# One shift per batch makes the exponentiated scores symmetric: half of the blocks computed, tiles aggregated untransposed, the mask turned as packed bytes

**Profiler page.** One profiled execution on the slowest core, in us unless ns is written; L12 is line 12 of the kernel. 1 busy time (PEld: TensorE's weight loads), 2 busy tenths in 40 slices (PEclk: granted clock), 3 DMA queues, 4 the chain that ended last, 5 costly groups with the idle time before them and its releaser, 6 DMA issues.

```text
span 294.8 us, 6240 instructions
## 1 busy us (share of the span) xinstructions
PE 277.5 (94%) x2017; PEld 256.4 (87%) x2017; DVE 235.1 (80%) x558; ACT 183.5 (62%) x349; POOL 146.0 (50%) x143
## 2 busy tenths in 40 slices
PE   7187999999999999999999999999999999999982
PEld 7157899999999999999999999999999999999972
DVE  3759888887998789887998789887998789677750
ACT  1316796449754796459755796568755696565450
POOL 3813775249541785349642684339633693452000
PEclk9859999999999999999999999999999999999997
DMA  5992039150731729250642619250641835010101
GB/s 160 416 336 84 3 92 381 65 181 0 258 135 43 278 71 370 92 178 0 229 162 48 272 49 368 117 178 0 207 184 42 287 138 180 0 38 0 38 0 42
DMA packets 26083, 42.19 MB, mean 143 GB/s; under 512 B 1488, under 2 KB 17872, under 8 KB 26064
## 3 DMA queue, kind: packets, MB, share of 16 engines
q1 hardware_dynamic: 26064, 41.95, 40.7%
HBM read 37.75 MB, written 4.19 MB: 142 GB/s over the span
## 4 chain that ended last, share of the span: by engine, by line
PE 90%; DVE 4%; issue 1%; POOL 1%; DMA 1%; ACT 1%; DVEq 0%; SPq 0%; ACTq 0%; POOLq 0%
PE agg L328 39%; PE scores L303 30%; PE pT L319 19%; PE turn L292 2%; DVE h_sb L533 1%; DMA x_in<-in_x 1%; POOL rstd L244 1%; ACT probT L377 1%; DVE h_sb L536 0%; DVE masked L474 0%; DVE leaky L463 0%; PE pT L292 0%; DVE stats L441 0%; ACT haT_hi L398 0%; DVE hT_lo L454 0%
## 5 line engine op out<-in xcount | busy, mean ns | idle before, releaser
L226 POOL TENSOR_SCALAR mask<-adj_sb 128x1024 bf16<-128x1024 uint32 x64 | 110.7, 1730 | 63.4 <-DVE neg_max L474 60.1
L328 PEld LDWEIGHTS agg<-h_sb,probT 128*128 128x128 f32 x1024 | 123.9, 192 | 7.2 <-issue 1.0
L328 PE MATMUL agg<-h_sb,probT 128*128 128x128 f32 x1024 | 124.8, 275 | 1.0 <-ACT probT L377 1.0
L377 ACT COPY probT<-pT 128x512 f32<-128x512 f32 x128 | 68.8, 592 | 75.9 <-PE pT L319 75.9
L474 DVE CUSTOM_DVE_ANT_0 masked<-mask,scores 128x1024 f32<-128x1024 bf16 x64 | 78.0, 1219 | 35.8 <-PE scores L303 24.2
L382 ACT ACTIVATE prob<-leaky,bias 128x1024 f32<-128x1024 f32 x64 | 74.6, 1166 | 6.2 <-DVE leaky L463 6.1
L463 DVE SCALAR_TENSOR_TENSOR leaky<-masked 128x1024 f32<-128x1024 f32 x64 | 77.9, 1217 | 0.0
L319 PE MATMUL pT<-ident,prob 128*128 128x128 f32 x512 | 66.4, 273 | 1.6 <-ACT prob L382 1.6
L319 PEld LDWEIGHTS pT<-ident,prob 128*128 128x128 f32 x512 | 58.1, 141 | 2.4 <-ACT prob L382 2.3
L303 PE MATMUL scores<-hT_hi,haT_lo 128*128 128x512 f32 x128 | 57.4, 448 | 1.0 <-DVE haT_lo L456 0.9
L303 PE MATMUL scores<-hT_hi,haT_hi 128*128 128x512 f32 x128 | 51.8, 404 | 0.0
(11 more groups left out here) (38 smaller groups left out, 126.7 us busy)
## 6 DMA issues: line engine op xcount, KB each, us to landing
adj_sb<-in_adj SPq DMA_DIRECT2D x32, 1024.0 KB, 6.7
out<-o_sb SPq DMA_DIRECT2D x16, 256.0 KB, 4.0
x_in<-in_x SPq DMA_DIRECT2D x7, 512.0 KB, 3.8
x_in<-in_x SPq DMA_DIRECT2D x2, 256.0 KB, 3.1
a_col<-in_L_gnn_a SPq DMA_DIRECT2D x4, 0.5 KB, 2.3
```

What stands on the lines that cost most here:

```text
L226: eng.tensor_scalar(mask[:, k % MASK_SLOTS], adj_sb[:, k // 2 % ADJ_SLOTS, k % 2].bitcast(U32), -BIG, BIG, ALU.mult, ALU.add).then_inc(mas ...
L328: ins = eng.matmul(agg[:, :], probT[:, b * P:(b + 1) * P], h_sb[:, slot, b], start=(b == 0), stop=(b == T - 1))
L377: nc.scalar.copy(probT[:, j * HALF:(j + 1) * HALF], pT[:, j]).then_inc(probT_ready, 1)
```

**Starting point.**

- median of 3 runs: 295.82 us (295.22 to 296.38)
- span of the profiled execution (its own time): 294.8 us, 6240 instructions
- TensorE (PE) busy: 277.5 us, 94%
- VectorE (DVE) busy: 235.1 us, 80%
- ScalarE (ACT) busy: 183.5 us, 62%
- GpSimd (POOL) busy: 146.0 us, 50%
- moved by DMA: 42.19 MB, mean 143 GB/s
- granted TensorE clock, mean: 0.978

**Reference program.**

```python
h = jnp.maximum(_layernorm(x, axis=-1), 0.0)
...
s = jnp.einsum('bid,bjd->bij', hidden * a, hidden)    # for a0, a1, a2, a3
return jax.nn.leaky_relu(s, LEAKY_SLOPE)              # slope 0.2
...
alpha = jnp.where(adj == 1, e0, NEG_INF)              # adj == 2, 3, 4: e1, e2, e3
alpha = jax.nn.softmax(alpha, axis=-1)
return jnp.matmul(alpha, hidden)
...
x = x + _L0_gnn_ref(h, adj, ...)
```

**Change tried.** With one shift for a whole batch, E = exp(leaky(s) - shift) is a symmetric matrix: row tile t computes only columns from its diagonal block on, in one or two pieces of at most 512 columns (12 a batch, 4,608 columns of 8,192), and the blocks left of the diagonal are turned from the tiles above. ScalarE computes max(-0.8 s, 0), VectorE adds it to s and keeps the maximum; the exponential is taken nine steps later, when the batch's maximum has gone through TensorE to all partitions. GpSimd packs `adj` + 64 as bytes, four tile columns to a 32-bit word; TensorE turns these words in 16 blocks a batch through the PSUM tile `left`, and ScalarE copies them to SBUF. P = (byte - 64) * E is formed on VectorE in a right part (from E) and a left part (from the turned blocks in `left`), with columns of P as rows of the transposed probabilities, so that TensorE aggregates tiles without a transposition: each of a step's eight matmuls adds to another of eight PSUM accumulators, kept for the batch. A column of ones behind `h` gives the row sums. A small multiple of the sum of all rows is added for rows without neighbours. GpSimd scales and adds `x`. VectorE looks for codes other than 0 and 1 in the turned bytes. The loop over the batches is unrolled: 64 steps and a lag of 11. The general path is written anew. The core of the diff, with added lines only:

```diff
--- before.py
+++ after.py
...
+    EXP_LAG, P_LAG, LAG = 9, 10, 11
...
+    W8_SLOTS = 12
...
+    WIDTH = [N - P * t for t in range(T)]
+    PIECES = [((0, WIDTH[t] // 2, 0), (WIDTH[t] // 2, WIDTH[t], 1)) if WIDTH[t] > HALF else ((0, WIDTH[t], t % 2),)
+              for t in range(T)]
...
+        scores = ps("scores", [P, 2, HALF])
+        left = ps("left", [P, N])
+        acc = ps("acc", [P, 3, HALF])
...
+                def pack(g):
+                    slot = g // 2 % ADJ_SLOTS
+                    eng.wait_ge(adj_loaded[slot], 16 * (g // 2 // ADJ_SLOTS + 1))
+                    if g >= W8_SLOTS:
+                        eng.wait_ge(codes_turned, 2 * ((g - W8_SLOTS) // T) + 2)
+                    eng.tensor_scalar(w8[:, g % W8_SLOTS].rearrange("p (q w e) -> p q e w", q=2, e=4),
+                                      adj_sb[:, slot, g % 2].rearrange("p (q e w) -> p q e w", q=2, e=4).bitcast(U32),
+                                      1.0, float(ZERO), ALU.mult, ALU.add).then_inc(packed, 1)
...
+                def sum_rows(c):
+                    rows = h_sb[:, c % HS]
+                    eng.wait_ge(h_ready, (c + 1) * T)
+                    eng.tensor_tensor(hs4[:, :, :], rows[:, 0:4, 0:D + 1], rows[:, 4:8, 0:D + 1], ALU.add).then_inc(halved, 1)
+                    eng.wait_ge(halved, 2 * c + 1)
+                    eng.tensor_tensor(hs2[:, :, :], hs4[:, 0:2], hs4[:, 2:4], ALU.add).then_inc(halved, 1)
+                    eng.wait_ge(halved, 2 * c + 2)
+                    if c:
+                        eng.wait_ge(seed_summed, c)
+                    eng.tensor_tensor(hs1[:, :], hs2[:, 0], hs2[:, 1], ALU.add).then_inc(summed, 1)
...
+                def add_seed(b):
+                    eng.wait_ge(evicted, 3 * b + 3)
+                    eng.wait_ge(seed_ready, b + 1)
+                    eng.tensor_tensor(agg_sb[:, :, 0:D + 1], agg_sb[:, :, 0:D + 1],
+                                      seed[:, b % 4, :].unsqueeze(1).to_broadcast([P, T, D + 1]), ALU.add).then_inc(seeded, 1)
+                def finish(b):
+                    eng.wait_ge(inv_ready, b + 1)
+                    if b:
+                        eng.wait_ge(stored, 16 * b)
+                    eng.tensor_tensor(o_sb[:, :, :], agg_sb[:, :, 0:D],
+                                      inv[:, b, :].unsqueeze(2).to_broadcast([P, T, D]), ALU.mult).then_inc(scaled, 1)
+                    eng.wait_ge(scaled, b + 1)
+                    eng.tensor_tensor(o_sb[:, :, :], o_sb[:, :, :], x_sb[:, b % XS], ALU.add).then_inc(o_ready, 1)
...
+                def score_tile(g):
+                    c, t = g // T, g % T
                     rows = slice(t * P, (t + 1) * P)
+                    if t == 0:
+                        eng.wait_ge(lo_ready, 2 * c + 1)
+                    for i, lo, hi, bank in pieces(g):
+                        if t == 0 and hi == N:
+                            eng.wait_ge(lo_ready, 2 * c + 2)
+                        if before[i] is not None:
+                            eng.wait_ge(leaky_ready, before[i] + 1)
+                        cols = slice(t * P + lo, t * P + hi)
+                        for n, (lhs, rhs) in enumerate(((haT_lo, hT_hi), (haT_hi, hT_lo), (haT_hi, hT_hi))):
+                            ins = eng.matmul(scores[:, bank, 0:hi - lo], lhs[:, c % 2, rows], rhs[:, c % 2, cols],
                                             start=(n == 0), stop=(n == 2))
+                        ins.then_inc(scores_ready, 1)
...
+                def turn_left(n):
+                    b, t = n // T, n % T
+                    eng.wait_ge(e_ready, n)
+                    if t > 1 or b:
+                        eng.wait_ge(p_ready, parts_to(n - 1))
+                    eng.wait_ge(codes_ready, 2 * b + (1 if t == 1 else 3 if t == T - 1 and b < B - 1 else 2))
+                    for i in range(t):
+                        ins = eng.transpose(left[:, i * P:(i + 1) * P], e_tile(b * T + i)[:, (t - i) * P:(t - i + 1) * P],
+                                            ident[:, :])
+                    ins.then_inc(left_ready, 1)
+                def turn_codes(s, b, q):
+                    eng.wait_ge(packed, (b + 1) * T)
+                    if s - P_LAG >= 0:
+                        eng.wait_ge(p_ready, parts_to(s - P_LAG))
+                    for i in range(T):
+                        ins = eng.transpose(left[:, i * P:(i + 1) * P],
+                                            w8[:, (b * T + i) % W8_SLOTS, q * HALF:(q + 1) * HALF].bitcast(F32), ident[:, :])
+                    ins.then_inc(codes_turned, 1)
+                def add_block(n, i):
+                    return eng.matmul(acc_block(i), pm[:, n % PS, i * P:(i + 1) * P], h_sb[:, n // T % HS, n % T, 0:D + 1],
+                                      start=(n % T == 0 and i % PER_BANK == 0), stop=(n % T == T - 1), skip_group_check=True)
...
+                def aggregate(n):
+                    b = n // T
+                    eng.wait_ge(p_ready, parts_to(n))
+                    for i in range(T):
+                        if n % T == 0 and i % PER_BANK == 0 and b:
+                            eng.wait_ge(evicted, 3 * (b - 1) + i // PER_BANK + 1)
+                        ins = add_block(n, i)
+                        if n % T == T - 1 and i in (2, 5):
+                            ins.then_inc(acc_ready, 1)
+                    ins.then_inc(agg_done, 1)
...
+                for s in range(LAST):
+                    if s < G:
+                        score_tile(s)
+                    if P_LAG <= s < G + P_LAG and (s - P_LAG) % T:
+                        turn_left(s - P_LAG)
+                    if LAG <= s < LAST - 2:
+                        aggregate(s - LAG)
+                    elif s == LAST - 1:
+                        aggregate_last()
+                    if s == 2:
+                        spread_a()
+                    if s % T == 0 and T <= s <= G:
+                        spread_max(s, s // T - 1)
+                        turn_codes(s, s // T - 1, 0)
+                    if s % T == 3 and s >= T and s < G + T:
+                        turn_codes(s, s // T - 1, 1)
+                    if s in turn_at:
+                        turn_h(s, *turn_at[s])
+                    if s in seed_at:
+                        for c in seed_at[s]:
+                            sum_seed(s, c)
...
+                def below_zero(g):
+                    for i, lo, hi, bank in pieces(g):
+                        eng.wait_ge(scores_ready, i + 1)
+                        if i >= RS:
+                            eng.wait_ge(leaky_ready, i - RS + 1)
+                        nc.scalar.activation(below[:, i % RS, 0:hi - lo], scores[:, bank, 0:hi - lo], ACT.Relu,
+                                             scale=SLOPE - 1.0).then_inc(below_ready, 1)
+                def exponential(n):
+                    eng.wait_ge(neg_shift_ready, n // T + 1)
+                    nc.scalar.activation(e_tile(n), e_tile(n), ACT.Exp, bias=neg_shift[:, n // T:n // T + 1]).then_inc(e_ready, 1)
+                def keep_codes(b, q):
+                    eng.wait_ge(codes_turned, 2 * b + q + 1)
+                    if b:
+                        eng.wait_ge(p_ready, parts_to((b - 1) * T + q * HT + HT - 1))
+                        eng.wait_ge(odd_ready, 2 * (b - 1) + q + 2)
+                    nc.scalar.copy(w_t[:, q], left[:, :]).then_inc(codes_ready, 1)
...
+                def leaky_scores(g):
+                    b, t = g // T, g % T
+                    if t < 2:
+                        if b >= 3:
+                            eng.wait_ge(left_ready, turned_to((b - 3) * T + T - 1))
+                    elif b >= 2:
+                        eng.wait_ge(left_ready, turned_to((b - 2) * T + T - 1))
+                    for i, lo, hi, bank in pieces(g):
+                        eng.wait_ge(below_ready, i + 1)
+                        eng.tensor_tensor_reduce(e_tile(g)[:, lo:hi], scores[:, bank, 0:hi - lo], below[:, i % RS, 0:hi - lo],
+                                                 1.0, -3.0e38, ALU.add, ALU.max,
+                                                 row_max[:, b % 2, i % PER_BATCH:i % PER_BATCH + 1]).then_inc(leaky_ready, 1)
...
+                def right_part(n):
+                    b, t = n // T, n % T
+                    eng.wait_ge(e_ready, n + 1)
+                    eng.wait_ge(codes_ready, 2 * b + t // HT + 1)
+                    if n >= PS:
+                        eng.wait_ge(agg_done, n - PS + 1)
+                    eng.scalar_tensor_tensor(pm[:, n % PS, t * P:N], codes(n)[:, t * P:N], float(ZERO), e_tile(n),
+                                             op0=ALU.subtract, op1=ALU.mult).then_inc(p_ready, 1)
+                def left_part(n):
+                    t = n % T
+                    eng.wait_ge(left_ready, turned_to(n))
+                    eng.scalar_tensor_tensor(pm[:, n % PS, 0:t * P], codes(n)[:, 0:t * P], float(ZERO), left[:, 0:t * P],
```

(211 more changed lines are left out.)

727 lines of the change are left out of this document (415 added, 312 removed).

**Estimate beforehand.** TensorE bounded the kernel before; after, TensorE and VectorE, tied by hand-offs, were to take about 30 us a batch. Start 14, fill 18, full steps 201, steps without scores 25 and end 6 us gave 264 us, range 245 to 287.

**Outcome.** Change in run time: +4.4%.

The changed kernel takes 308.87 us (306.91 to 309.84) against 296.1 us: 1.044 times as long, 95% interval 1.039 to 1.048. It is slower by 13 us where 32 us less were forecast. The profiled execution spans 308.1 us. A few executions of a kernel run over 1.5% longer than its fastest, and a kernel's time is given as the median of the others.

The account below looks back on a forecast made before the run.

Parts of the forecast that it names:

- VectorE priced without GpSimd: VectorE's batch: leaky about 7 us, masked product 9.8, look at codes 2.4, splits, statistics and small operations some 6; 25 us.
- The fill: Before the first aggregation: 14 us until scores start, then 11 steps bound by packing at 1.73 us, about 18 us.
- Hand-offs: Codes turn in the PSUM bank that the left parts use: twice a batch engines follow each other, 2 us each allowed.
- TensorE: TensorE's work per batch, turning h included: about 26.5 us against 34.5; alone it would end near 230 us.
- The rival: Byte-strided packing on GpSimd at twice 1.73 us: 38 us a batch, kernel about 316 us; slower by over 0.5%: 0.08.
- from the first to the last aggregation: 53 full steps at 3.8 us, 201 us, and 11 steps without scores at 2.3 us, 25 us; 226 us forecast.
- the tail: After the last aggregation: the last outputs and the flag, 6 us.

**Why the prediction was wrong.**

**The main cause.** While GpSimd reads SBUF, a VectorE operation with two operands in SBUF stands still if GpSimd was first. VectorE had such operations before: the leaky one reads `masked` twice, 77.9 us in all. The right products of mask and E and the looks at the codes are no more, 71.0 and 22.1 us with some 27 us of blocking in them. New is that GpSimd reads for longer, busy for 194.5 us against 146.0, and that VectorE often comes second. With GpSimd's large operations replaced by writes of constants, busy for 213.6 us in all, and one more buffer for x, the kernel took 291.88 us; with the buffer alone it took 310.24 us. With five buffers writes of the same length took 295.98 us against 308.87. Blocking is therefore worth 18 us by the one pair and 13 us by the other, as much as the 13 us by which the change is slower, or more. Without it the change would be about even, 0.987 and 1.000 times the kernel before; with shorter writes it took 282.78 us, 0.956 times. These runs leave out the mask, the division and the sum with x, so they are no kernels to use.

**The step that failed: VectorE priced without GpSimd.** The prediction took 1.22 us per 1,024 elements from the leaky operation before and called VectorE's load 25 us a batch. As work that was right: without GpSimd's reads VectorE is busy 24.05 us in a batch of 30.2. In the changed kernel it is busy 28.45 us of 33.86, 4.4 us of them blocked (3.6 and 3.4 us in the next two batches). Of the 25 us, the 6 us for splits, statistics and small operations stand in none of the rows that the prediction names. The profile before showed hardly any of it in VectorE's own durations, since GpSimd was the one that waited there. Its mask operations in the trace of the kernel before (min/median/max ns), and one of them beside the leaky operation that was ahead of it:

```profile
L226 POOL TENSOR_SCALAR mask<-adj_sb x64: 1044/2015/2113, 9.4 to 266.0; 128x1024 bf16<-128x1024 uint32 x64
```

```profile
98.89 1.22 DVE L463 SCALAR_TENSOR_TENSOR leaky<-masked 128x1024 f32<-128x1024 f32 x1
```

```profile
99.00 2.01 POOL L226 TENSOR_SCALAR mask<-adj_sb 128x1024 bf16<-128x1024 uint32 x1
```

A spread of 1044 to 2113 ns in one shape was the sign. Of the 64 mask operations 45 began while a leaky operation ran, and each of them ended 0.90 to 0.91 us after it; the other 19 took 1.04 to 1.05 us. That stayed off the path, as GpSimd was busy for half of the time, and in steady state TensorE for all of it. Seven times VectorE came second, with the operation on 128x1 ahead of the leaky one: it took 0.38 us or more instead of 0.16.

The Trainium skill ("SBUF — State Buffer", section "Who interferes with whom") states that a VectorE instruction with two SBUF inputs contends with a GpSimd instruction that reads SBUF, not with one that only writes, and that the order of issue decides who blocks. The traces agree: 896 columns took 1553 ns on average with reads and 1068 ns with writes, and before the change the leaky operation, issued first, kept its 1.22 us while the mask operation beside it took 2.01.

**The fill.** The prediction gave 18 us to eleven steps without aggregation, bound by packing. They take 37 us, from the first scores at 14.7 us to 51.8. Packing was no bound: the shortest took 1.32 us a tile, not 1.73, which was the mean of a mask operation that often waited; and eight tiles at 1.73 us are 13.8 us, so 4 of the 18 us had no source. In these steps scores, ScalarE's part and VectorE's part follow each other through two PSUM banks, and the preparation of the second batch stands in the same queues. The longest waits in the fill of the changed kernel (us in total, times, longest):

```profile
ACT below L641 <- PE scores L495: 14.7, 13, 2.5
POOL neg_mean L380 <- DVE mv L740: 12.2, 3, 6.9
PEld scores L495 <- DVE row_max L759: 5.9, 7, 1.6
PEld turn L459 <- ACT h_sb L626: 5.8, 2, 3.7
```

How much of this the low clock costs isn't shown: with TensorE products added that nothing needs, it rose from 0.70 to 0.91 and the kernel took 311.33 us, but these products took 17.7 us of TensorE themselves. The whole delay isn't a loss: with a fixed shift, unturned codes and a lag of 3 the kernel took 289.15 us, and 297.05 us with a lag of 11. The cause of the fill's length stays open: the runs show the waits, and without GpSimd's reads the first aggregation comes at 46.4 us instead of 51.8, but what would bring it to the forecast 32 wasn't tried.

**Hand-offs.** Two stalls of 2 us a batch were allowed for the codes' way through the PSUM tile that they share with the left parts. VectorE's idle time in the steady batch is 33.86 - 28.45 = 5.4 us, so waits of that size are there. But with the codes not turned, the work of that on TensorE and ScalarE gone too, the kernel took 297.05 us, 1.5 us less a batch: by that figure the codes' part is smaller than the 4 us allowed. The products were blocked 6 us longer in that run, so the part can be larger than 1.5 us; the rest of the idle time the runs don't divide.

**TensorE.** 26.5 us a batch were forecast against 34.5, and it is busy 27.88 us. This part nearly held, though turning `h`, about 2 us a batch in the 34.5, was put at about 1 in the 26.5; the engine just no longer sets the end.

**The rival.** The way to a slower kernel that the prediction named was a byte-strided packing at twice its time. Packing took 1.32 us at least, against 1.04 us for the mask operation, so 1.27 times and not twice; its mean is lower only because it waited less. GpSimd did make the kernel slower, but mainly by blocking VectorE. Its own length, which the sum had left off the path, is worth up to 9 us, the step from 291.88 to 282.78 us when its writes are made shorter, from 213.6 to 134.8 us of busy time, though with five buffers for x and not six.

**The account.** The forecast stands 44 us below the profiled 308.1: 20 us in the fill, 22 us from the first to the last aggregation, 2.5 us in the tail. With GpSimd's reads replaced by short writes, first to last aggregation takes 225 us against 226 forecast, but GpSimd is busy 60 us less there, so the agreement is in part luck: with the longer writes and six buffers it takes 233 us. The first aggregation still comes at 46.4 and 48.0 us in these runs.

**What to carry to other kernels.**

When work moves to GpSimd, count what VectorE does at that time with two operands in SBUF: here each such pair ran one after the other, the one issued second waiting, and a balance of busy times by engine hid it. Operations of one shape with a spread of durations in the trace before, even on an engine with time to spare, show who waits for whom. And where TensorE is relieved while another engine has nearly its load, price the new step by that engine's durations under its new neighbours.

**What was not expected of the hardware.**

- GpSimd's reads stopped VectorE for the whole rest of the read, then the operation took no longer than one alone (120.66 to 123.47 us, the read ending at 122.52, against 1.06 us for the shortest); one-input reads (packing) blocked as well as two-input ones.
- Writes of constants by GpSimd, 128x1024 in 0.95 us as bytes or as float32, left the products within 0.8 us in all of their shortest times.
- The copies that spread the maximum read only one tile from SBUF and were stopped all the same: 0.23 us alone, 1.12 us under a packing, and up to 0.97 us under a write of constants.
- GpSimd's two-input operations took 2.2 us (128x1032) and 2.4 us (128x1024) at the shortest, in float32, the one-input packing with strided byte writes 1.32 us.
